# Seven PSUM evacuations of a decoder block's last expert group moved from ScalarE to VectorE, with the orders of all engines written anew

## The chip, the core and the metric

The kernel runs on one core of one Trainium2 chip. The metric is the device time of one execution in microseconds; the figure for a kernel is the median of its runs. One execution per kernel is also profiled, and its times are those of the rows below, counted from the start of its span.

## What is computed

The reference is one decoder layer over x of shape (16, 128, 128) in float32, three residual blocks one after the other:

```python
x = x + rwkv(layernorm(x))                    # time mixing, a scan over 128 steps
x = x + cross_attention(layernorm(x), ctx)    # 16 heads, 77 context rows
# experts: 8 dense experts, gates by entmax over the logits
logits = xt @ Wr + br
gates  = entmax_bisect(logits)                # alpha 1.5
h      = relu(xt @ W1[e] + b1[e])             # 128 -> 512, for every expert
y      = h @ W2[e] + b2[e]                    # 512 -> 128, for every expert
x      = x + sum over e of gates[e] * y[e]
```

Every token goes through all 8 experts, so the experts are the largest part of the matrix work.

## The kernel before

**Staging.** Tokens are worked in groups of batches: groups 0 and 1 hold two batches (256 tokens), groups 2, 3 and 4 four batches (512 tokens). The mixing block runs in eight chunks of two batches. The attention of a group comes ahead of its experts, and the engines overlap the attention of one group with the experts of the group before it. Group 4, the last, has no attention beside it: from its first expert matmul to the end, only expert work is left.

**One expert.** The 512 hidden features are four steps of 128 (FT = 4), so a group has 32 steps "hidden" and 32 steps "down". A step "hidden" is three matmuls into a bank_z (L1405 to L1407: the factors are split into a high and a low part, and three of the four products are taken). ScalarE then reads the bank twice, through relu with the bias: hid_hi (L846) and hid (L850). GpSimd subtracts the two and writes hid_lo (L638). A step "down" is three matmuls of the hidden parts with w2 into bank_y (L1433 to L1435); the four steps of an expert accumulate there. When the fourth has ended, the expert's output is taken from bank_y into yT with the bias added (ScalarE, L870). TensorE turns yT by four transposes into a bank_m (step "gated", L1447), and VectorE multiplies each batch by its gate and adds it to the residual (L1221, four instructions a group of four batches). The last expert of group 4 is split in two halves, so that its second half's work lies beside the first half's (L1424 to L1426, L866).

**What waits for what.** There is one bank_y. The first step "down" of an expert therefore waits until the expert before it has been taken out:

```python
                if s % FT == 0 and n > 0:
                    pe.wait_ge(y_ready, n // FT)
```

yT has two buffers, bank_z two, hid two, hid_hi and hid_lo four. The two banks bank_m are shared by all transposes and small products in the order in which TensorE issues them, and each waits for the one two places earlier to be emptied.

**Gates.** For each group, TensorE computes the logits (step "router", L1385). VectorE then works out entmax in closed form: step "router" (L1164 to L1169), step "support" (12 instructions in a chain, each waiting for the one before, L1178 to L1191, on tiles of at most 256 columns), then a square root on GpSimd (L681) and step "gates" (L1199 to L1205). Only "gated" of this group needs the gates; it cannot run on VectorE before them.

**The order of the work.** Nothing is scheduled at run time. A table PLACES gives, for each engine (SyncE, GpSimd, ScalarE, TensorE, VectorE), each kind of step a list of places; the engine issues its steps by rising place, with the waits that each step writes down. So what stands behind a waiting step on an engine waits too. SyncE issues all DMAs. The steps are named here as kind, group, number: down 4.3 is the fourth down step (the last one of expert 0) in group 4.

Of the kernel before, what the change touches and what calls it, by code (L numbers as in the profile page):

```python
# [106 lines left out]

def chunk_of(i):

    c = max(c for c in range(len(CHUNKS)) if CSTART[c] <= i)  # L110
    return c, i - CSTART[c]


def group_of(i):
# [7 lines left out]
        "load": (0, 3, 6, 9, 13, 14, 16, 17, 18, 22, 23, 31, 33, 34, 35, 38),  # L122
        "replicate": (1, 2, 4, 11, 15, 20, 21, 27, 28, 49, 52, 56, 57, 67, 68, 73),
        "keys": (5, 8, 12, 24, 30, 36, 37, 45, 47, 53, 54, 61, 65, 71, 74, 78),
        "stack": (7, 10, 19, 29, 32, 39, 42, 46, 48, 55, 58, 64, 66, 72, 75, 79),
        "query": (None, 25, 40, 43, 50, 59, 69, 76),
        "ask": (None, 26, 41, 44, 51, 60, 70, 77),
        "store": (62, 63, 80, 81, 82),
# [19 lines left out]
    "scalar": {
        "turn0": (0, 8, 11, 25, 31, 41, 82, 339),
        "key": (1, 14, 21, 36, 68, 232, 293, 346),  # L150
        "value": (2, 10, 15, 38, 78, 265, 314, 358),
        "exp": (3, 4, 5, 6, 18, 20, 26, 27, 30, 37, 39, 40, 61, 62, 72, 73, 79, 80, 124, 161, 255, 264, 266, 273,
            327, 328, 330, 331, 354, 355, 373, 395),
        "receptance": (7, 22, 23, 35, 70, 270, 301, 353),
        "keys": (9, 16, 17, 55, 75, 113, 122, 208, 226, 278, 281, 329, 362, 408, 416, 462),
        "split": (12, 13, 19, 29, 32, 42, 44, 52, 54, 65, 69, 107, 112, 123, 141, 153),
        "turn1": (24, 63, 131, 193, 245, 334, 388, 429),
        "query": (28, 66, 136, 198, 249, 340, 392, 432),
        "scores": (33, 34, 46, 47, 50, 51, 57, 58, 91, 93, 97, 98, 108, 109, 114, 116, 166, 167, 174, 175, 179, 180,
            185, 187, 227, 228, 233, 234, 243, 247, 250, 252, 283, 286, 292, 296, 306, 307, 320, 321, 359, 368, 369,  # L160
            370, 376, 378, 389, 393, 417, 420, 437, 442, 443, 444, 465, 466, 471, 472, 481, 490, 496, 497, 506, 507),
        "turn_probs": (43, 45, 48, 49, 53, 56, 59, 60, 95, 96, 104, 105, 111, 115, 117, 118, 172, 173, 177, 178, 182,
            184, 195, 197, 230, 235, 242, 244, 248, 251, 254, 256, 285, 295, 297, 298, 311, 312, 324, 326, 361, 372,
            374, 379, 381, 382, 391, 401, 428, 440, 441, 449, 453, 454, 468, 470, 478, 480, 485, 498, 504, 505, 509,
            511),
        "turn_heads": (64, 67, 120, 132, 186, 209, 257, 267, 309, 344, 394, 405, 463, 493, 512, 522),
        "turn2": (71, 74, 144, 146, 205, 225, 271, 282, 332, 377, 404, 410, 484, 515, 521, 523),
        "hidden": (76, 77, 81, 83, 84, 85, 90, 92, 94, 103, 106, 110, 119, 121, 125, 130, 133, 134, 135, 142, 143,
# [1337 lines left out]
```

## Time and profile before

| | |
|---|---|
| median of three runs | 357.85 us (357.31 to 359.12) |
| profiled execution | 357.42 us, its span 355.6 us |
| granted TensorE clock, mean over the span | 0.992 |
| busy share of the span: TensorE matmuls | 93% |
| busy share: VectorE, ScalarE, GpSimd | 74%, 80%, 71% |

The span runs from the first to the last instruction of the program; the rest of an execution's time lies around it. A matmul in the trace lasts longer than the distance to the next one's start, since they are pipelined, so the pace is read from the starts. For each instruction the trace tells how long its engine sat idle before it and who ended that wait.

### The profile page before, as it was taken

Reading aid. Unit: us, or ns where it says so; the run is one execution under the profiler, and the core shown is the slowest. Engines: PE = TensorE matmul, PEld = TensorE weight load, DVE = VectorE, ACT = ScalarE, POOL = GpSimd, SP = SyncE. Lnnn points to the kernel's source line nnn. Section 1 sums busy time; section 2 is a strip of 40 time slices with the busy share of each in tenths; the row PEclk is TensorE's granted clock in tenths of the full one; section 3 lists DMA queues with packets and bytes.
Section 4 is the critical chain, followed back from the end, with each engine's and each line's share of the span. In section 5 each row is a group of like instructions: output and inputs, shape, how many; then the busy total and the mean of one; then the engine's idle time right before and its main releaser. Section 6 shows DMA issues by size and latency. Waiting matters only on the chain.

```text
span 355.6 us, 7197 instructions
## 1 busy us (share of the span) xinstructions
PE 330.1 (93%) x2058; PEld 287.8 (81%) x2058; DVE 263.6 (74%) x767; ACT 285.7 (80%) x653; POOL 251.1 (71%) x296
## 2 busy tenths in 40 slices
PE   3686898998989999999999999999999998999995
PEld 2464787898879999998888888888888886888884
DVE  6999999889898887889897867887445425857213
ACT  3345576988989998888988888879888984999993
POOL 2677675976986674666889657867576664899883
PEclk9899999999999999999999999999999999999998
DMA  6547284532511324233015033133011000000000
GB/s 193 119 139 165 72 181 123 132 84 77 146 7 49 99 69 107 53 84 64 3 46 136 21 64 89 23 78 100 30 48 47 0 2 0 1 31 1 3 0 30
DMA packets 32647, 24.16 MB, mean 68 GB/s; under 512 B 23136, under 2 KB 27584, under 8 KB 32608
## 3 DMA queue, kind: packets, MB, share of 16 engines
q1 hardware_dynamic: 32608, 23.70, 26.4%
q8 instruction: 17, 0.28, 0.3%
q14 instruction: 22, 0.18, 0.2%
HBM read 17.67 MB, written 6.01 MB: 67 GB/s over the span
## 4 chain that ended last, share of the span: by engine, by line
PE 69%; POOL 10%; DVE 9%; issue 7%; ACT 4%; DMA 1%; DVEq 0%; POOLq 0%; ACTq 0%
PE bank_z L1405 7%; PE bank_z L1406 7%; PE bank_y L1433 7%; PE bank_z L1407 7%; PE bank_y L1435 7%; PE bank_y L1434 7%; PE bank_o L1354 5%; POOL hid_lo L638 4%; PE bank_m L1337 4%; PE bank_m L1447 3%; PE bank_s L1328 2%; POOL rstd L649 2%; PE bank_o L1358 2%; POOL w_lo L624 2%; PE bank_m L1305 1%
## 5 line engine op out<-in xcount | busy, mean ns | idle before, releaser
L638 POOL TENSOR_TENSOR hid_lo<-hid,hid_hi 128x512 fp32r<-128x512 f32 (+1 forms) x160 | 171.7, 1085 | 54.4 <-ACT hid L850 51.2
L846 ACT ACTIVATE hid_hi<-bank_z,pk 128x512 fp32r<-128x512 f32 (+1 forms) x160 | 96.8, 605 | 13.6 <-PE bank_z L1407 7.0
L850 ACT ACTIVATE hid<-bank_z,pk 128x512 f32<-128x512 f32 (+1 forms) x160 | 96.8, 605 | 0.9 <-POOL hid_lo L638 0.7
L1405 PE MATMUL bank_z<-x_hi,w_lo 128*128 128x512 f32 (+1 forms) x160 | 62.3, 389 | 1.8 <-DVE x_lo L973 1.1
L1433 PE MATMUL bank_y<-hid_hi,w_lo 128*128 128x512 f32 (+1 forms) x156 | 60.1, 385 | 0.3 <-POOL hid_lo L638 0.2
L1221 DVE SCALAR_TENSOR_TENSOR resid<-bank_m,gates,resid 128x128 f32<-128x128 f32 x126 | 36.2, 344 | 27.0 <-PE bank_m L1447 26.5
L1406 PE MATMUL bank_z<-x_lo,w_hi 128*128 128x512 f32 (+1 forms) x160 | 56.1, 351 | 0.0
L1407 PE MATMUL bank_z<-x_hi,w_hi 128*128 128x512 f32 (+1 forms) x160 | 55.9, 349 | 0.0
L1435 PE MATMUL bank_y<-hid_lo,w_hi 128*128 128x512 f32 (+1 forms) x156 | 54.2, 347 | 0.0
L1434 PE MATMUL bank_y<-hid_hi,w_hi 128*128 128x512 f32 (+1 forms) x156 | 54.0, 346 | 0.0
L1122 DVE TENSOR_REDUCE smax<-bank_s 128x4 f32<-128x308 f32 x64 | 29.7, 471 | 17.3 <-PE bank_s L1328 17.2
L1354 PEld LDWEIGHTS bank_o<-vbd,probT 128*128 128x128 f32 x256 | 34.0, 192 | 1.4 <-ACT probT L828 0.2
L1405 PEld LDWEIGHTS bank_z<-x_hi,w_lo 128*128 128x128 f32 x160 | 30.3, 189 | 5.9 <-issue 2.3
L828 ACT ACTIVATE probT<-bank_m 128x256 f32<-128x256 f32 x64 | 27.3, 440 | 8.4 <-PE bank_m L1337 8.0
L1407 PEld LDWEIGHTS bank_z<-x_hi,w_hi 128*128 128x128 f32 x160 | 30.1, 188 | 4.3
L1354 PE MATMUL bank_o<-vbd,probT 128*128 128x18 f32 x256 | 32.7, 248 | 0.0
L1435 PEld LDWEIGHTS bank_y<-hid_lo,w_hi 128*128 128x128 f32 x156 | 29.3, 188 | 4.0
L1433 PEld LDWEIGHTS bank_y<-hid_hi,w_lo 128*128 128x128 f32 x156 | 29.5, 189 | 3.7 <-issue 0.5
L1406 PEld LDWEIGHTS bank_z<-x_lo,w_hi 128*128 128x128 f32 x160 | 30.4, 190 | 2.5
L1434 PEld LDWEIGHTS bank_y<-hid_hi,w_hi 128*128 128x128 f32 x156 | 29.6, 190 | 2.1
L819 ACT ACTIVATE prob<-gaps 128x512 f32<-128x512 f32 x64 | 27.6, 465 | 4.5 <-DVE gaps L1131 4.2
L1131 DVE TENSOR_TENSOR gaps<-bank_s,smax 128x308 f32<-128x308 f32 x64 | 29.7, 474 | 1.2
(147 smaller groups left out, 670.1 us busy)
## 6 DMA issues: line engine op xcount, KB each, us to landing
k_stack<-k_spill SPq DMA_DIRECT2D x16, 308.0 KB, 3.8
w_raw<-w SPq DMA_DIRECT2D x16, 256.0 KB, 3.0
q_stack<-q_spill SPq DMA_DIRECT2D x7, 384.0 KB, 3.5
k_stack<-k_spill SPq DMA_DIRECT2D x16, 154.0 KB, 3.9
q_spill<-q_parts SPq DMA_DIRECT2D x7, 256.0 KB, 2.2
k_spill<-k_parts SPq DMA_DIRECT2D x64, 19.2 KB, 1.7
resid<-x SPq DMA_DIRECT2D x8, 128.0 KB, 3.1
k_spill<-hid SPq DMA_DIRECT2D x3, 308.0 KB, 2.6
```

Source lines behind the costliest of these rows:

```text
L638: nc.gpsimd.tensor_tensor(hid_lo[:, i % HIDS, 0:n], hid[:, i % HS, 0:n], hid_hi[:, i % HIDS, 0:n].bitcast(F32), ALU.subtract).then_inc(hid ...
L846: nc.scalar.activation(hid_hi[:, i % HIDS, 0:n], z, ACT.Relu, bias=bias)
L850: nc.scalar.activation(hid[:, i % HS, 0:n], z, ACT.Relu, bias=bias).then_inc(hid_ready, 1)
L1122: done(st, v.tensor_reduce(smax[:, u % 2, :], s, AX_X, ALU.max))
L1221: ins = v.scalar_tensor_tensor(r, src[:, b * C:(b + 1) * C], gates[:, g % 2, b, e:e + 1], r, ALU.mult, ALU.add)
L1354: ins = mm(outputs()[:, at], probT[:, n % 3, k * P:(k + 1) * P], vbd[:, i % 3, at], start=(q == 0 and k == 0), stop=False)
L1405: mm(z, w1_lo[:, at], hi, start=True, stop=False)
L1406: mm(z, w1_hi[:, at], lo, start=False, stop=False)
L1407: mm(z, w1_hi[:, at], hi, start=False, stop=True).then_inc(z_full, 1)
L1433: mm(y, w2_lo[:, at], hi, start=(s % FT == 0), stop=False)
L1434: mm(y, w2_hi[:, at], hi, start=False, stop=False)
L1435: ins = mm(y, w2_hi[:, at], lo, start=False, stop=(s % FT == FT - 1))
```

## The change

In group 4, the outputs of experts 0 to 6 are taken out of bank_y by VectorE, with one instruction each of 128x512 that adds the bias; ScalarE's instruction for them goes away. Expert 7's two halves and all outputs of groups 0 to 3 stay with ScalarE. The step on VectorE waits for bank_y to be full and for the transposes that last read the same yT buffer. Besides, all five lists of places are new. The sets of steps are otherwise the same.

```diff
+def on_vector(g, e):
+
+    return g == G - 1 and e < E - 1
...
@@ scalar: down
                 e = s // FT
                 i = E * g + e
+                if on_vector(g, e):
+                    return
                 act.wait_ge(y_full, i + 1)
...
@@ vector
+            def down(st):
+                _, g, s = st
+                e = s // FT
+                i = E * g + e
+                dve.wait_ge(y_full, i + 1)
+                wait_full(dve, ("gated", (i - 2) // E, (i - 2) % E))
+                v.tensor_scalar(yT[:, i % 2, 0:tok(g)], bank_y[:, 0:tok(g)], part("b2")[:, e:e + 1], None, ALU.add)\
+                    .then_inc(y_ready, 1)
...
@@ PLACES, vector (the numbered places of the seven new steps among None)
+            None, None, None, None, None, None, None, None, None, None, None, None, None, 453, None, None, None, 456,
+            None, None, None, 457, None, None, None, 460, None, None, None, 462, None, None, None, 464, None, None,
+            None, 467, None, None, None, None),
```

**VectorE, in group 4, from the end of step "support" on.** Before (L1190 and L1191 end "support"; L1221 is "gated 3.7", L1199 begins "gates 4"):

```order
L1190 SCALAR_TENSOR_TENSOR spread<-spread,moments 128x4
L1191 TENSOR_TENSOR spread<-spread,inv 128x4
L1221 SCALAR_TENSOR_TENSOR resid<-bank_m,gates,resid 128x128 x4
L1199 TENSOR_TENSOR mean<-mean,root 128x4
L1200 TENSOR_TENSOR xs<-xs,mean 128x32
```

Now (line numbers of the changed kernel; L1231 is the new step, L1247 the old L1221, here of gated 3.6 and 3.7):

```order
L1207 SCALAR_TENSOR_TENSOR spread<-spread,moments 128x4
L1208 TENSOR_TENSOR spread<-spread,inv 128x4
L1231 TENSOR_SCALAR yT<-bank_y,pk 128x512
L1247 SCALAR_TENSOR_TENSOR resid<-bank_m,gates,resid 128x128 x8
L1231 TENSOR_SCALAR yT<-bank_y,pk 128x512 x2
L1216 TENSOR_TENSOR mean<-mean,root 128x4
```

The output of expert 0 stands behind the whole chain of "support"; gated 3.6, which stood ahead of "support", stands behind it too; the outputs of experts 1 and 2 stand ahead of "gates 4".

**TensorE, in group 4, around the first step down of expert 1 (down 4.4).** Before (L1433 to L1435 are down 4.3, then hidden 4.7 and 4.8, and down 4.4):

```order
L1433 MATMUL bank_y<-hid_hi,w_lo 128x512
L1434 MATMUL bank_y<-hid_hi,w_hi 128x512
L1435 MATMUL bank_y<-hid_lo,w_hi 128x512
L1405 MATMUL bank_z<-x_hi,w_lo 128x512
L1406 MATMUL bank_z<-x_lo,w_hi 128x512
L1407 MATMUL bank_z<-x_hi,w_hi 128x512
L1405 MATMUL bank_z<-x_hi,w_lo 128x512
L1406 MATMUL bank_z<-x_lo,w_hi 128x512
L1407 MATMUL bank_z<-x_hi,w_hi 128x512
L1433 MATMUL bank_y<-hid_hi,w_lo 128x512
```

Now (L1459 to L1461 are down 4.3, L1431 to L1433 hidden 4.7, and then down 4.4):

```order
L1459 MATMUL bank_y<-hid_hi,w_lo 128x512
L1460 MATMUL bank_y<-hid_hi,w_hi 128x512
L1461 MATMUL bank_y<-hid_lo,w_hi 128x512
L1431 MATMUL bank_z<-x_hi,w_lo 128x512
L1432 MATMUL bank_z<-x_lo,w_hi 128x512
L1433 MATMUL bank_z<-x_hi,w_hi 128x512
L1459 MATMUL bank_y<-hid_hi,w_lo 128x512
```

Down 4.4 has moved one hidden step forward. Ahead of this piece, the router of group 4 has moved from behind hidden 4.1 to behind hidden 4.0, and gated 3.7 from ahead of down 4.3 to ahead of hidden 4.3.

**TensorE, near the end.** Before (hidden 4.31, the transposes of expert 6, and the first matmul of down 4.28):

```order
L1405 MATMUL bank_z<-x_hi,w_lo 128x512
L1406 MATMUL bank_z<-x_lo,w_hi 128x512
L1407 MATMUL bank_z<-x_hi,w_hi 128x512
L1447 MATMUL bank_m<-pk,yT 128x128 x4
L1424 MATMUL bank_y<-hid_hi,w_lo 128x256
```

Now (hidden 4.31, then the transposes of experts 5 and 6):

```order
L1431 MATMUL bank_z<-x_hi,w_lo 128x512
L1432 MATMUL bank_z<-x_lo,w_hi 128x512
L1433 MATMUL bank_z<-x_hi,w_hi 128x512
L1473 MATMUL bank_m<-pk,yT 128x128 x8
L1450 MATMUL bank_y<-hid_hi,w_lo 128x256
```

The transposes of expert 5, which stood ahead of down 4.27 and hidden 4.31, now lie between expert 6's last matmul and expert 6's transposes.

## Rows read from the trace of the kernel before

**Rows 1.** The page's first part: busy us, share of the span, instructions.

```profile
PE 330.1 (93%) x2058; PEld 287.8 (81%) x2058; DVE 263.6 (74%) x767; ACT 285.7 (80%) x653; POOL 251.1 (71%) x296
```

**Rows 2.** Busy time by stretch: its length, then each engine's busy us (instructions), clock, DMA.

```profile
0.00:20.00 20.00, 10.56 (x39) 8.09 (x40) 16.43 (x65) 6.86 (x16) 8.41 (x31) 0.91 0.53 142
20.00:40.00 20.00, 14.27 (x71) 10.81 (x69) 19.49 (x49) 9.81 (x27) 16.23 (x20) 1.00 0.63 160
...
300.00:320.00 20.00, 18.95 (x92) 15.70 (x93) 13.19 (x29) 18.09 (x31) 16.15 (x13) 1.00 0.04 14
320.00:340.00 20.00, 20.00 (x97) 16.34 (x96) 9.02 (x23) 18.60 (x31) 17.54 (x15) 1.00 0.01 2
```

**Rows 3.** Timeline of TensorE in group 4: start us, us, what [idle before <-releaser].

```profile
301.05 0.47 PE L1405 MATMUL bank_z<-x_hi,w_lo 128*128 128x512 f32 x1 [1.06 <-DVE x_lo L973]
...
311.30 0.40 PE L1405 MATMUL bank_z<-x_hi,w_lo 128*128 128x512 f32 x1
...
312.01 0.39 PE L1433 MATMUL bank_y<-hid_hi,w_lo 128*128 128x512 f32 x1
```

**Rows 4.** Timeline of VectorE in group 4, steps router and support and what is between.

```profile
303.52 0.19 DVE L1164 SCALAR_TENSOR_TENSOR xs<-bank_m,br_half 128x32 f32<-128x32 f32 x1 [1.70 <-PE bank_m L1385]
...
303.97 0.74 DVE L1169 TENSOR_TENSOR xs<-xs,top 128x32 f32<-128x32 f32 x1
...
305.84 0.42 DVE L1178 TENSOR_TENSOR pair<-xs 128x256 f32<-128x256 f32 x1
306.29 1.41 DVE L1181 SCALAR_TENSOR_TENSOR pair<-pair 128x256 f32<-128x256 f32 x1
...
308.19 0.71 DVE L1183 TENSOR_SCALAR inside<-excess 128x32 f32<-128x32 f32 x1
...
311.45 1.22 DVE L1189 TENSOR_TENSOR spread<-mean,moments 128x4 f32<-128x4 f32 x1
312.70 0.16 DVE L1190 SCALAR_TENSOR_TENSOR spread<-spread,moments 128x4 f32<-128x4 f32 x1
312.90 1.27 DVE L1191 TENSOR_TENSOR spread<-spread,inv 128x4 f32<-128x4 f32 x1
314.08 1.12 DVE L1221 SCALAR_TENSOR_TENSOR resid<-bank_m,gates,resid 128x128 f32<-128x128 f32 x4
```

**Rows 5.** Timeline of GpSimd beside it.

```profile
303.37 9.28 POOL L638 TENSOR_TENSOR hid_lo<-hid,hid_hi 128x512 fp32r<-128x512 f32 x7 [4.22 <-ACT hid L850]
312.85 1.30 POOL L638 TENSOR_TENSOR hid_lo<-hid,hid_hi 128x512 fp32r<-128x512 f32 x1 [0.20 <-ACT hid L850]
...
318.26 1.02 POOL L681 TENSOR_TENSOR root<-spread,half 128x4 f32<-128x4 f32 x1
```

**Rows 6.** Timeline of VectorE: first and last instruction of support in group 3.

```profile
236.68 0.43 DVE L1178 TENSOR_TENSOR pair<-xs 128x256 f32<-128x256 f32 x1
...
241.44 0.16 DVE L1191 TENSOR_TENSOR spread<-spread,inv 128x4 f32<-128x4 f32 x1
```

**Rows 7.** The page's groups: VectorE's widest instruction that reads PSUM; busy, mean ns | idle.

```profile
L1131 DVE TENSOR_TENSOR gaps<-bank_s,smax 128x308 f32<-128x308 f32 x64 | 29.7, 474 | 1.2
```

**Rows 8.** Timeline of VectorE at the end of group 4's attention.

```profile
299.18 0.35 DVE L960 TENSOR_SCALAR xn_attend<-resid,mv,rstd 128x128 f32<-128x128 f32 x1 [0.95 <-POOL rstd L649]
300.50 0.29 DVE L973 TENSOR_TENSOR x_lo<-bank_m,x_hi 128x128 fp32r<-128x128 f32 x1 [0.97 <-ACT x_hi L742]
```

**Rows 9.** Timeline of TensorE near the end, around the transposes of expert 6.

```profile
347.14 0.40 PE L1407 MATMUL bank_z<-x_hi,w_hi 128*128 128x512 f32 x1
347.73 0.63 PE L1447 MATMUL bank_m<-pk,yT 128*128 128x128 f32 x4 [0.19 <-ACT yT L870]
348.11 0.36 PE L1424 MATMUL bank_y<-hid_hi,w_lo 128*128 128x256 f32 x1
```

**Rows 10.** Groups of instructions from 300 us to the end: ScalarE's output instruction.

```profile
L870 ACT ACTIVATE yT<-bank_y,pk 128x512 f32<-128x512 f32 x8 | 5.5, 689 | 0.1
```

**Rows 11.** Timeline of TensorE in the start: the transposes of chunk 1.

```profile
13.86 0.44 PE L1254 MATMUL bank_m<-pk,xn_mix 128*128 128x128 f32 x2 [2.60 <-DVE xn_mix L960]
```

More of the change, by code:

```diff
@@ L121 @@
     "sync": {
[L122 to L128, printed above, removed]
+        "load": (0, 1, 7, 9, 12, 13, 14, 17, 18, 19, 20, 30, 31, 32, 33, 37),
@@ L145 @@
+        "denominator": (4, 14, 20, 30, 74, 110, 129, 145),
+        "split": (6, 10, 13, 15, 16, 18, 19, 22, 24, 25, 38, 43, 44, 51, 60, 70),
+        "stats1": (11, 21, 47, 65, 91, 125, 142, 157),
+        "stats2": (27, 28, 53, 56, 80, 87, 104, 105, 123, 136, 149, 153, 178, 187, 192, 195),
+        "hidden": (31, 32, 33, 34, 35, 36, 37, 39, 40, 42, 45, 46, 48, 49, 50, 52, 54, 55, 57, 58, 59, 61, 62, 63,
[6 rows of a table added]
             224, 225, 226, 227, 228),
-        "support": (41, 77, 114, 164, 207),
+        "support": (41, 75, 115, 164, 204),
@@ L156 @@
[L156 to L161, printed above, removed]
@@ L168 @@
-        "hidden": (76, 77, 81, 83, 84, 85, 90, 92, 94, 103, 106, 110, 119, 121, 125, 130, 133, 134, 135, 142, 143,
[7 rows of a table removed]
-        "down": (86, 87, 88, 89, 99, 100, 101, 102, 126, 127, 128, 129, 137, 138, 139, 140, 148, 149, 150, 151, 157,
[7 rows of a table removed]
+        "turn0": (0, 8, 11, 22, 32, 41, 81, 339),
+        "key": (1, 14, 20, 36, 71, 230, 293, 344),
+        "value": (2, 9, 13, 38, 78, 265, 314, 360),
+        "exp": (3, 4, 5, 7, 18, 19, 23, 25, 33, 37, 40, 42, 53, 60, 67, 70, 80, 82, 128, 161, 262, 264, 267, 268,
+            326, 327, 332, 333, 355, 356, 379, 384),
@@ new lines @@
+        "hidden": (81, 82, 84, 87, 88, 93, 95, 98, 100, 105, 113, 119, 120, 128, 136, 140, 141, 148, 149, 154, 155,
[7 rows of a table added]
+        "router": (85, 167, 332, 493, 623),
+        "down": (91, 92, 94, 97, 102, 106, 107, 108, 116, 125, 132, 133, 143, 144, 145, 152, 157, 159, 164, 165, 170,
[7 rows of a table added]
+        "gated": (135, 151, 156, 166, 176, 205, 228, 230, 250, 275, 293, 318, 334, 346, 351, 366, 379, 395, 406, 429,
+            447, 464, 488, 505, 522, 528, 546, 563, 575, 617, 626, 627, 644, 653, 663, 671, 681, 690, 691, 696),
@@ L262 @@
-        "router": (118, 176, 273, 393, 451),
-        "support": (133, 177, 275, 394, 453),
-        "gates": (149, 203, 285, 405, 455),
-        "gated": (154, 163, 167, 175, 182, 197, 207, 208, 220, 235, 246, 260, 274, 279, 286, 297, 305, 317, 327, 342,
-            358, 367, 390, 398, 406, 407, 412, 424, 428, 450, 452, 454, 456, 457, 458, 459, 460, 461, 462, 463),
+        "stats0": (0, 3, 4, 9, 10, 15, 16, 42),
+        "norm0": (1, 2, 7, 8, 21, 22, 25, 32, 43, 44, 65, 68, 80, 105, 144, 161),
@@ new lines @@
+        "consts": (5,),
+        "maximum": (6, 30, 46, 67, 107, 234, 287, 320),
+        "exponent": (11, None, 12, 13, 36, None, 38, 39, 47, None, 48, 66, 81, None, 82, 93, 113, None, 145, 150,
+            235, None, 244, 249, 298, None, 302, 305, 325, None, 329, 330),
+        "weighted": (14, 41, 72, 99, 120, 253, 310, 349),
+        "scan_den": (17, 49, 73, 101, 151, 254, 312, 351),
+        "scan_num": (18, 50, 91, 115, 178, 258, 314, 360),
+        "numerator": (19, 23, 51, 56, 92, 94, 117, 118, 191, 199, 259, 277, 315, 318, 361, 362),
@@ L267 @@
+        "router": (119, 174, 273, 393, 451),
+        "support": (132, 175, 276, 394, 452),
+        "gates": (146, 212, 286, 403, 458),
+        "gated": (149, 163, 166, 173, 176, 193, 208, 209, 221, 238, 248, 264, 275, 278, 281, 294, 306, 316, 326, 345,
+            359, 370, 387, 398, 404, 405, 413, 424, 431, 449, 454, 455, 459, 461, 463, 465, 466, 468, 469, 470),
+        "down": (None, None, None, None, None, None, None, None, None, None, None, None, None, None, None, None,
[9 rows of a table added]
     },
```

143 lines of the change are left out of this document (66 added, 77 removed), and 80 rows, old and new, of the table PLACES.

## The prediction

> **What bounds the kernel now.** I read the page's engine shares first. TensorE's matmuls are busy 93% of the span, more than ScalarE's 80%, VectorE's 74% and GpSimd's 71% [rows 1], so the first question for each stretch is whether TensorE waits there. The busy time by stretch answers it [rows 2]: in the first 40 us TensorE is busy 10.56 and 14.27 of 20 us while VectorE reaches 19.49 of 20, so the start is VectorE's; between 320 and 340 us TensorE shows 20.00 of 20, with ScalarE at 18.60 and GpSimd at 17.54. The part that the change is about is group 4, from 301 us on. There I read starts, not busy time: from the first expert matmul at 301.05 on, 512-column matmuls start 0.23 us apart ((312.01 - 311.30) / 3 = 0.237 at the place that matters below) [rows 3], and I find no gap in them up to 347.14. ScalarE is nearly full beside it, but TensorE does not wait for it until the very end: at 347.14 the last hidden matmul starts, and the transposes behind it start only at 347.73, released by ScalarE's output instruction yT [rows 9]. So in group 4 each microsecond in which TensorE is made to wait is added to the time, and a microsecond less on ScalarE is worth nothing except at that one place.
>
> **Term 1: ScalarE loses seven instructions.** Seven times 0.69 us [rows 10] is 4.8 us less on ScalarE, all of it beside a gapless TensorE. I cost it at nothing in the body. At the end it gives something: expert 6's transposes started 0.59 us behind the last hidden matmul instead of 0.23 [rows 9], a stall of 0.36 us. Now VectorE takes expert 6's output behind down 4.27, and hidden 4.31 (0.70 us) and expert 5's transposes (0.38 us by the distance 347.73 to 348.11) [rows 9] lie in between, 1.1 us of cover for an instruction of 0.68 us (term 2) and its start. The stall goes: **-0.36**. What is late next is GpSimd's last hid_lo; hidden 4.31 itself now comes 0.4 us earlier, so it stays hidden.
>
> **Term 2: VectorE gets seven instructions of 128x512 from PSUM.** The trace has none. The nearest rows are L1131 with 308 columns at 0.474 us [rows 7] and L973 with 128 columns at 0.29 [rows 8]: 1.0 ns a column, which gives 0.474 + 204 x 0.001 = **0.68 us**. The bounds are 0.47 (the narrower row) and 1.41 us, the longest time that an instruction here shows [rows 4]. VectorE is busy 13.19 and 9.02 of 20 us in group 4 [rows 2], so seven of them fit in time. The question is where they stand.
>
> **Term 3: where the first one stands.** Down 4.4 may start only when expert 0's output has left bank_y. Before, ScalarE did that and was never late. Now the instruction stands on VectorE behind the whole step support. That step took from 305.84 to 312.90 + 1.27 = 314.17, which is 8.33 us for twelve tiny instructions [rows 4]. Most of that is not work: L1190 on a 128x4 tile takes 0.16 us, and L1189 and L1191 on the same tile take 1.22 and 1.27 [rows 4]. The long ones end together with GpSimd's instructions. GpSimd ran seven hid_lo back to back from 303.37, 9.28 / 7 = 1.33 us each, so they end at 306.02, 307.35, 308.67 and so on to 312.65, and the eighth at 314.15 [rows 5]; VectorE's L1181 ends at 307.70, L1183 at 308.90, L1189 at 312.67, L1191 at 314.17 [rows 4]. One instruction gets through at each such edge. L1190 was free only since GpSimd was idle for 0.20 us just then, waiting for ScalarE [rows 5].
>
> When does VectorE get there now? TensorE starts group 4 a little later: gated 3.5 (1.12 us, as the other L1221 rows [rows 4]) now stands between the last norm, which ends at 299.53, and x_lo, which started at 300.50 [rows 8]. So x_lo starts at 300.65, and group 4 is **+0.15** late. The router's logits, one hidden step (0.70) earlier, reach VectorE at 303.52 - 0.70 + 0.15 = 302.97 [rows 4], and L1169 at about 303.4, just ahead of GpSimd's first hid_lo at 303.37 + 0.15 = 303.5, so it should run free. L1178 then starts at 303.6. It and seven more (L1181, L1183, L1185, L1188, L1189, L1190, L1191) each need an edge. The first edge is at 304.8; GpSimd then misses some 0.2 us, since hidden 4.1 is behind the router; seven more edges give 304.8 + 0.2 + 7 x 1.33 = **314.3**. I give L1190 no free pass, for the 0.20 us gap came when ScalarE had the output instruction ahead of a hid, and that is what the change takes away. With the pass it is 313.0. The output instruction ends at 314.3 + 0.68 and the matmul starts some 0.2 us behind (x_lo's end at 300.79 to 301.05 [rows 3, 8] is 0.26): 315.2.
>
> And TensorE? Down 4.4 started at 312.01 with nine hidden and four down steps, the router and two gated steps ahead of it. Now the same stand ahead but for one hidden step, so TensorE is there at 312.01 - 0.70 + 0.15 = 311.46 [rows 3]. It stalls 315.2 - 311.5 = **+3.7 us**, and what is behind it in its queue (down 4.5, hidden 4.8 and all else) waits too. GpSimd can't hide it: it has done its eighth hid_lo and has no ninth.
>
> The bounds of the stall: below, support as fast as in group 3, where it took from 236.68 to 241.60, 4.9 us [rows 6]. From 303.6 that is 308.5, ahead of expert 0's last matmul, so no stall. Above, one more edge, 5.0 us. I take 3.7, since group 4's own rows are the nearest: GpSimd has nothing else to do there and runs without pause.
>
> A second thing about the new instruction: L1183, the same operation (TENSOR_SCALAR) from SBUF, took 0.71 us for 32 columns and ended at a GpSimd edge [rows 4], whereas L1221, which reads PSUM, took its 1.12 us for four at 314.08 beside a running hid_lo [rows 4]. I go by the one that reads PSUM: no waiting for GpSimd. If the operation decided instead, the first one would also wait for GpSimd's root (1.02 us [rows 5]), a stall of 4.7 and a time one microsecond above mine.
> The Trainium skill, page "SBUF — State Buffer", section "Who interferes with whom", says that tensor_scalar can take the port pair shared with GpSimd in its 2-port modes, and that a VectorE instruction with at most one SBUF input outside those modes does not contend. By that the trace's L1183 and L1221 both agree, and the new instruction with its PSUM source should not wait.
>
> Later outputs are not late: behind down 4.7, 4.11 and so on there stand two hidden steps and a gated one, 1.8 us, ahead of the next expert. Gates 4 now begin behind expert 2's output. That leaves gated 4.0 just in time for gated 4.2's bank, with some 0.2 us to spare.
>
> **Term 4: the orders anew.** In the 300 us ahead, the moves are of two places on average. What TensorE does is the same, and from 120 us on it has no gaps to give. In the start VectorE is full [rows 2], and moving its steps doesn't make them fewer. I take 0, with 1.5 us to either side.
>
> **Sum.** 0.15 + 3.7 - 0.36 = +3.5 us on the profiled execution's 357.42, so 360.9. The median of the runs is 0.43 above that execution, and I forecast the median: **361.3 us**. What a measurement can tell from no change is about 0.5%, 1.8 us.
>
> **Rivals.**
> *Support slips through (not slower; 0.15).* VectorE finds GpSimd idle at some edges, as in group 3 [rows 6]: support ends ahead of 311, the stall is none, and the time is 357.85 + 0.15 - 0.36 = 357.6. It decides at an end of support of 310.6, since 0.68 and 0.2 behind it is TensorE's 311.5. Against it: it takes three free passes or more, and GpSimd had one gap in eight.
> *ScalarE was the bound (faster; 0.04).* If matmuls in group 4 were paced by ScalarE (18.6 of 20 us [rows 2]), the 4.8 us taken off it would come back: 357.85 - 4.8 = 353.1 at most. Against it: the even 0.23 us between starts [rows 3] and a ScalarE that waits for TensorE.
> The Trainium skill, page "Trainium Kernel Development and Optimization", section "Performance Expectations", calls matmul busy time a bad measure of how near a kernel is to its limit and weight-load busy time a good one. By that TensorE has room here (16.34 of 20 us of loads from 320 to 340 us); I hold the starts against it.
> *The start gets shorter (0.13).* Norm 0.1 now runs right behind the first maximum, so the wait of 2.60 us for it [rows 11] may go. If all came through: 361.3 - 2.6 = 358.7. Against it: VectorE has no room there, and the steps pushed back are those of chunk 0 that all attention waits for.
> *A second stall (0.10).* Gates 4 take one edge more, gated 4.0 is late, gated 4.2 waits: 361.3 + 1.3 = 362.6. The same time results if the outputs wait for GpSimd.
>
> **The numbers.** My case has 0.58, with 359.3 to 362.8 as its own range (a free pass and a better start, or 1.5 us the other way). The range 357.2 to 363.1 takes in the first rival's 357.6, the third's and the last's, and leaves out some 0.15. Slower by over 0.5% means above 359.6: nearly all of my case and the last rival, 0.66. Within 0.5%: the first rival and most of the third, 0.22. Faster: the second's 0.04, and 0.08 for a shorter start that meets a support that slips through.
>
> **What would show it.** Right: in the changed profile TensorE's first matmul into bank_y of expert 1 shows an idle of 2.4 to 5 us released by VectorE's yT; the support rows end at hid_lo ends, last at about 314; the yT rows last 0.68 us; ScalarE idles. Wrong: support ends by 310.6, or a yT row lasts over 1 us, or TensorE comes to group 4 more than 1.5 us earlier or later than 301.2.

## The result, and the profile after

The changed kernel takes **360.66 us** (median of 8 runs, 359.94 to 361.38), the kernel before beside it 357.84 us (8 runs, 357.31 to 359.12). The ratio is 1.0072, 95% interval 1.0055 to 1.0089: slower by more than 0.5%. The forecast was 361.3 us. The size and the sign came out, but not where the time goes. The profiled execution took 361.2 us, its span 359.4 against 355.6. The eight runs lie in two clumps, four from 359.94 to 360.19 and four from 361.13 to 361.38, and the profiled one is of the upper, while that of the kernel before (357.42) is of its lower clump (six of eight up to 357.93, two at 359.1), so the two traces lie 3.8 us apart and the medians 2.8.

The page's first part, and busy time by stretch (columns as in [rows 2]):

```profile
PE 333.0 (93%) x2058; PEld 288.6 (80%) x2058; DVE 269.7 (75%) x774; ACT 280.9 (78%) x646; POOL 250.9 (70%) x296
...
0.00:20.00 20.00, 12.17 (x49) 9.80 (x50) 16.65 (x66) 7.04 (x16) 8.95 (x32) 1.00 0.49 138
20.00:40.00 20.00, 14.12 (x57) 9.76 (x56) 18.03 (x44) 7.43 (x19) 14.26 (x18) 0.86 0.59 160
300.00:320.00 20.00, 18.57 (x90) 14.39 (x90) 13.10 (x35) 13.21 (x24) 13.59 (x13) 1.00 0.04 14
320.00:340.00 20.00, 20.00 (x96) 16.33 (x95) 9.77 (x23) 16.55 (x28) 17.20 (x14) 1.00 0.00 0
```

Seven instructions have gone from ScalarE to VectorE (653 to 646, 767 to 774). ScalarE is emptier in group 4, and TensorE there is nearly as full as before (18.57 and 20.00 us for 18.95 and 20.00). What differs stands in the second stretch: VectorE, which had 19.49 of 20 us [rows 2], has 18.03, and TensorE's granted clock is 0.86 instead of 1.00.

**Group 4 first**, since the forecast put the loss there. TensorE at the group's start, around down 4.4 (line 1459; 1433 ends a hidden step), and near the end:

```profile
304.77 0.47 PE L1431 MATMUL bank_z<-x_hi,w_lo 128*128 128x512 f32 x1 [1.06 <-DVE x_lo L990]
...
315.05 0.39 PE L1433 MATMUL bank_z<-x_hi,w_hi 128*128 128x512 f32 x1
315.44 0.47 PE L1459 MATMUL bank_y<-hid_hi,w_lo 128*128 128x512 f32 x1
...
350.96 0.39 PE L1433 MATMUL bank_z<-x_hi,w_hi 128*128 128x512 f32 x1
351.19 1.03 PE L1473 MATMUL bank_m<-pk,yT 128*128 128x128 f32 x8
```

Group 4 begins at 304.77 instead of 301.05 [rows 3], which is 3.72 us late. From there to the end of the span it is 54.63 us, where before it was 355.6 - 301.05 = 54.55. So the group as a whole costs 0.1 us, and the 3.7 us are older than it. The stall of down 4.4 is 315.44 - 315.05 less the usual 0.23: **0.16 us, not 3.7**. Near the end the transposes start 0.23 us behind the last hidden matmul instead of 0.59 [rows 9]: the gain of 0.36 us came.

Why there was no stall is in VectorE's and GpSimd's rows, here VectorE's support from its first long instruction on, with the new step (line 1231) behind it:

```profile
307.21 1.45 DVE L1195 TENSOR_TENSOR pair<-xs 128x256 f32<-128x256 f32 x1
308.70 1.55 DVE L1198 SCALAR_TENSOR_TENSOR pair<-pair 128x256 f32<-128x256 f32 x1
...
310.74 0.70 DVE L1200 TENSOR_SCALAR inside<-excess 128x32 f32<-128x32 f32 x1
...
311.57 1.17 DVE L1202 TENSOR_TENSOR inside<-inside,xs 128x32 f32<-128x32 f32 x1
...
313.28 0.69 DVE L1205 TENSOR_TENSOR mean<-moments,inv 128x4 f32<-128x4 f32 x1
314.00 0.16 DVE L1206 TENSOR_TENSOR spread<-mean,moments 128x4 f32<-128x4 f32 x1
314.20 0.16 DVE L1207 SCALAR_TENSOR_TENSOR spread<-spread,moments 128x4 f32<-128x4 f32 x1
314.39 0.16 DVE L1208 TENSOR_TENSOR spread<-spread,inv 128x4 f32<-128x4 f32 x1
314.54 0.75 DVE L1231 TENSOR_SCALAR yT<-bank_y,pk 128x512 f32<-128x512 f32 x1
```

and GpSimd beside them:

```profile
308.67 5.28 POOL L653 TENSOR_TENSOR hid_lo<-hid,hid_hi 128x512 fp32r<-128x512 f32 x4 [0.29 <-ACT hid L865]
314.51 3.80 POOL L653 TENSOR_TENSOR hid_lo<-hid,hid_hi 128x512 fp32r<-128x512 f32 x3 [0.56 <-ACT hid L865]
```

GpSimd's four hid_lo, 5.28 / 4 = 1.32 us each, end at 309.99, 311.31, 312.63 and 313.95. VectorE's long instructions end at 310.25, 311.44, 312.74 and 313.97: one at each edge, or up to 0.26 us behind it, as was read before. But then GpSimd idles for 0.56 us, and the last three instructions, 0.2 us apart, all go through in that one gap. The forecast had each wait for an edge of its own, 1.33 us apart.

The rows also show where the gap comes from. GpSimd waits for ScalarE's hid, and ScalarE had waited for TensorE's hidden 4.5:

```profile
313.16 0.69 ACT L861 ACTIVATE hid_hi<-bank_z,pk 128x512 fp32r<-128x512 f32 x1 [0.85 <-PE bank_z L1433]
```

TensorE's new order has down 4.2 ahead of hidden 4.5 (places 632 and 633; before, hidden 4.5 stood at 631 and down 4.2 at 632), a move that the forecast left out. So hidden 4.5 starts 2.12 us behind hidden 4.4 (312.26 and 310.14), and before it was 1.39 (307.39 and 306.00).

**Then the start**, where the loss is. TensorE between 30 and 42 us (L1308 are the eight matmuls of the first queries; a pair of 256 columns at full clock is one of 0.59 us):

```profile
30.41 0.44 PE L1280 MATMUL bank_m<-pk,xn_mix 128*128 128x128 f32 x2 [1.63 <-DVE xn_mix L977]
31.32 3.56 PE L1308 MATMUL bank_z<-xT,wq 128*96 128x256 f32 x8 [0.47 <-ACT xT L747]
...
37.79 0.41 PE L1354 MATMUL bank_s<-k_stack,q_stack 97*128 97x308 f32 x1 [2.05 <-DVE gaps L1148]
...
38.42 1.06 PE L1291 MATMUL bank_m<-xT,w_now 128*128 128x256 f32 x2
```

The same eight matmuls in the trace of before, and its first expert matmul:

```profile
30.26 1.97 PE L1282 MATMUL bank_z<-xT,wq 128*96 128x256 f32 x8 [0.47 <-ACT xT L732]
...
60.57 0.35 PE L1405 MATMUL bank_z<-x_hi,w_lo 128*128 128x256 f32 x1
```

In the changed kernel TensorE idled 1.63 us, ran at half clock from about 31 us, idled 2.05 us and ran at half clock again at 38.4 to 41.2 us. VectorE waits for what comes of it:

```profile
34.01 0.69 DVE L1099 TENSOR_TENSOR q_stack<-bank_z,q_stack 32x512 fp32r<-32x512 f32 x1 [0.22 <-ACT q_stack L796]
35.55 0.69 DVE L1099 TENSOR_TENSOR q_stack<-bank_z,q_stack 32x512 fp32r<-32x512 f32 x1 [0.85 <-ACT q_stack L796]
...
42.84 0.69 DVE L1001 TENSOR_TENSOR_SCAN mx<-decay_row,k_sb 128x258 f32<-128x258 f32 x1 [0.56 <-ACT k_sb L765]
```

That is 1.63 us of idle on the engine that paces the start. Further on, TensorE waits for VectorE twice before the first expert matmul (the last row):

```profile
59.27 0.30 PE L1397 MATMUL bank_m<-pk,heads 128*128 128x128 f32 x1 [1.62 <-DVE q_parts L1113]
...
63.81 0.33 PE L1280 MATMUL bank_m<-pk,xn_attend 128*128 128x128 f32 x1 [1.40 <-DVE xn_attend L977]
...
65.05 0.35 PE L1431 MATMUL bank_z<-x_hi,w_lo 128*128 128x256 f32 x1
```

The first expert matmul stands at 65.05 us, and at 60.57 before: 4.5 us late. The first scores are 1.2 us late (34.75 against 33.55), the eighth 1.0 (49.82 against 48.78); so 3.4 us more are lost between 50 and 65 us. Between 65 and 301 us some 0.8 us come back.

The wait of 1.62 us has two parts in VectorE's rows, here with GpSimd's beside them (L1162 writes the heads that TensorE turns next, L1113 is "query 1", and "inverse 2.0" stands between them):

```profile
56.57 1.33 DVE L1070 SCALAR_TENSOR_TENSOR tb<-er,tc 128x256 f32<-128x256 f32 x1
...
58.10 0.29 DVE L1162 TENSOR_TENSOR heads<-bank_o,rsum 128x128 f32<-128x128 f32 x1
...
58.77 0.36 DVE L1113 TENSOR_TENSOR q_parts<-bank_m,q_parts 128x256 fp32r<-128x256 f32 x1
```

```profile
56.35 1.27 POOL L639 TENSOR_TENSOR w_lo<-w_raw,w_hi 128x512 fp32r<-128x512 f32 x1 [2.11 <-ACT w_hi L727]
```

The heads are written by 58.39, but the matmul starts at 59.27, behind query 1, which ends at 59.13 and empties the bank. On TensorE the product of query 1 now stands ahead of attended 0.0 (places 69 and 72; before, 70 and 69), and so the next transpose needs query 1's bank. The heads are late themselves: L1070 took 1.33 us beside GpSimd's w_lo, and the same instruction took 0.43 us before (at 53.99, ahead of w_lo at 54.72). What each part costs was not tested.

### The profile page after: what moved, and what is told of

Its sections match the earlier page's. It is cut to its first block, busy times and chain, and to the rows that moved or that the text cites. A ratio compares the mean times of both kernels' runs of the same rounds, so it can differ in the third digit from the quotient of the medians.

```text
span 359.4 us, 7197 instructions
## 1 busy us (share of the span) xinstructions
PE 333.0 (93%) x2058; PEld 288.6 (80%) x2058; DVE 269.7 (75%) x774; ACT 280.9 (78%) x646; POOL 250.9 (70%) x296
## 4 chain that ended last, share of the span: by engine, by line
PE 75%; DVE 15%; issue 4%; POOL 3%; ACT 2%; DMA 1%; DVEq 0%; ACTq 0%; POOLq 0%
PE bank_z L1431 8%; PE bank_y L1459 8%; PE bank_z L1432 8%; PE bank_z L1433 8%; PE bank_y L1461 7%; PE bank_y L1460 7%; PE bank_o L1380 5%; PE bank_m L1363 4%; PE bank_m L1473 4%; PE bank_s L1354 2%; DVE xn_mix L977 2%; PE bank_o L1384 2%; POOL rstd L664 2%; PE bank_m L1331 2%; PE bank_m L1280 1%
## 5 line engine op out<-in xcount | busy, mean ns | idle before, releaser
L861 ACT ACTIVATE hid_hi<-bank_z,pk 128x512 fp32r<-128x512 f32 (+1 forms) x160 | 96.9, 605 | 18.7 <-PE bank_z L1433 13.1
L1431 PE MATMUL bank_z<-x_hi,w_lo 128*128 128x512 f32 (+1 forms) x160 | 63.0, 394 | 1.2 <-DVE x_lo L990 1.1
L1459 PE MATMUL bank_y<-hid_hi,w_lo 128*128 128x512 f32 (+1 forms) x156 | 59.6, 382 | 0.0
L1433 PE MATMUL bank_z<-x_hi,w_hi 128*128 128x512 f32 (+1 forms) x160 | 55.8, 349 | 0.0
L1461 PE MATMUL bank_y<-hid_lo,w_hi 128*128 128x512 f32 (+1 forms) x156 | 54.2, 347 | 0.0
L1247 DVE SCALAR_TENSOR_TENSOR resid<-bank_m,gates,resid 128x128 f32<-128x128 f32 x126 | 36.1, 343 | 12.3 <-PE bank_m L1473 11.6
L1431 PEld LDWEIGHTS bank_z<-x_hi,w_lo 128*128 128x128 f32 x160 | 30.2, 189 | 5.6 <-DVE resid L1247 1.3
L1433 PEld LDWEIGHTS bank_z<-x_hi,w_hi 128*128 128x128 f32 x160 | 30.1, 188 | 4.3
L1459 PEld LDWEIGHTS bank_y<-hid_hi,w_lo 128*128 128x128 f32 x156 | 29.5, 189 | 3.9 <-issue 0.8
L1461 PEld LDWEIGHTS bank_y<-hid_lo,w_hi 128*128 128x128 f32 x156 | 29.3, 188 | 4.0
```

The lines of the kernel that those rows point to most:

```text
L861: nc.scalar.activation(hid_hi[:, i % HIDS, 0:n], z, ACT.Relu, bias=bias)
L1247: ins = v.scalar_tensor_tensor(r, src[:, b * C:(b + 1) * C], gates[:, g % 2, b, e:e + 1], r, ALU.mult, ALU.add)
L1431: mm(z, w1_lo[:, at], hi, start=True, stop=False)
L1433: mm(z, w1_hi[:, at], hi, start=False, stop=True).then_inc(z_full, 1)
L1459: mm(y, w2_lo[:, at], hi, start=(s % FT == 0), stop=False)
L1461: ins = mm(y, w2_hi[:, at], lo, start=False, stop=(s % FT == FT - 1))
```

## Experiments

Two theories stood against each other: the prediction's (a stall in group 4, the orders worth nothing) and one read from the two traces, the start theory (the start loses 4.5 us, group 4 nets zero). In the diffs, PLACES_BEFORE is the table of the kernel before, PLACES that of the change, and listed(engine, table) the engine's steps in that table's order.

### The change cut in two, in time

Every engine issues its steps by one table up to a cut, and then the rest by the other. All four kernels have this form, with other tables and cuts:

```diff
+CUT = {'sync': 27, 'gpsimd': 36, 'scalar': 86, 'tensor': 94, 'vector': 118}
+
 def program(engine):
+    head, tail = listed(engine, PLACES_BEFORE)[:CUT[engine]], listed(engine, PLACES)
+    return head + [st for st in tail if st not in set(head)]
```

**The start undone** (the cut above):

> The changed kernel with the first 65 us undone: every engine issues its steps in the order before up to about hidden 0.4, and from there in the order of the change, with the seven outputs of the last group on VectorE. As predicted (the loss is a stall of 3.7 us in the last group, the orders are worth nothing): 361 us. Start theory, from the two traces (TensorE begins the experts 4.5 us late at 65 us, and 0.8 us of it come back by 300 us; the last group is neutral): 357.0 to 357.9 us.

Measured: 357.75 us, ratio 0.9993 (0.9977 to 1.001). The first expert matmul is at 60.63 us. With the start as before, the whole rest of the change costs nothing that can be measured, the seven outputs on VectorE among it.

**The start alone** (the same cut, the tables exchanged, on_vector returns False):

> The other half of that cut: the order of the change up to about hidden 0.4, then the order before, and all outputs on ScalarE as before. As predicted: 357.8 us. Start theory: 361 to 362.3 us, with hidden 0.0 near 65.0 us on TensorE where before has it at 60.6 us.

Measured: 363.65 us (four runs), ratio 1.0142 (1.0116 to 1.0168), more than either theory expected of it. The first expert matmul is at 65.37 us, and the granted clock was 0.75, 0.50 and 0.72 in the three stretches of 5 us from 30 to 45. By 90 us it is 6.2 us late and stays so. With the order of the change up to the last group as well, the ratio is 1.0061 (the fourth run of this group). So the order of the change behind 65 us gives back a good part when the start is late, and nothing when it is not (the run above). Why is open.

**Group 4 alone** (cut at TensorE's hidden 4.0, PLACES_BEFORE ahead of it, outputs on VectorE):

> The order before until TensorE's hidden 4.0, then the order of the change with the seven outputs on VectorE: the change in the last group alone. As predicted: the first output stands behind support, and a stall of up to 3.7 us before down 4.4, 361 us. Start theory: the last group nets zero, 357.5 to 357.9 us, with a stall before down 4.4 of some 0.4 us and none of 0.36 us before the transposes of expert 6.

Measured: 358.96 us, ratio 1.0017 (0.9997 to 1.0037). The interval reaches from no change to 0.4%. The forecast's mechanism alone would have been 1.009. VectorE's last row of support and the new step, then TensorE at down 4.4 (line 1618):

```profile
311.12 0.16 DVE L1367 TENSOR_TENSOR spread<-spread,inv 128x4 f32<-128x4 f32 x1
311.30 0.75 DVE L1390 TENSOR_SCALAR yT<-bank_y,pk 128x512 f32<-128x512 f32 x1
```

```profile
311.79 0.39 PE L1592 MATMUL bank_z<-x_hi,w_hi 128*128 128x512 f32 x1
312.20 0.47 PE L1618 MATMUL bank_y<-hid_hi,w_lo 128*128 128x512 f32 x1
```

Support ends at 311.28 and the stall is 0.41 - 0.23 = 0.18 us, though TensorE came to group 4 at 301.26, where the forecast had it. So it is not the late start that saved the changed kernel from the stall.

**Group 4 undone** (the same cut, PLACES ahead of it, outputs on ScalarE):

> The order of the change until TensorE's hidden 4.0, then the order before with all outputs on ScalarE. As predicted: 357.8 us. Start theory: 360.7 to 361.2 us, TensorE at the last group's first hidden step near 304.8 us.

Measured: 360.57 us, ratio 1.0061 (1.0038 to 1.0085). That is the changed kernel's time without a single output on VectorE. Its profiled execution took 359.8 us and began group 4 at 303.43. It shows a half clock at 32.5 to 36 us and at 60 us, but none at 38 to 41, and its first expert matmul stands at 63.82, 1.23 us ahead of the changed kernel's profile, on the same orders up to there. So 1.2 us of the 4.5 differ between executions of the same orders, and 3.3 us are common to both.

The four agree: the loss is made ahead of 65 us, by the new orders there.

### What in the start costs

**More filling matmuls.** The kernel has steps "warm", which only keep TensorE busy. Fifteen more in the changed kernel:

```diff
+    if engine == "tensor":
+        at = steps.index(("turn", 1, 0, None) if ("turn", 1, 0, None) in steps else ("turn", 1, 0))
+        steps[at:at] = [("warm", 20 + j) for j in range(7)]
+        at = steps.index(("warm", 9)) + 1
+        steps[at:at] = [("warm", 27 + j) for j in range(8)]
```

> The changed kernel with 15 more idle-filling matmuls on TensorE (step warm, their result is not read): 7 ahead of turn 1.0, where TensorE idles 1.6 us before the first queries, and 8 behind the second scores, where it idles 2.05 us. Clock theory (the granted clock fell to 0.58 to 0.74 at 30 to 35 us and again at 37.5 to 42.5 us, which made the eight query matmuls last 3.56 instead of 1.97 us and left VectorE idle for 0.22 + 0.85 + 0.56 us): the clock stays at 1.00 there, hidden 0.0 near 63.4 us instead of 65.05, 359.0 us. Order theory (what costs is what VectorE issues at 55 to 65 us): 360.7 us, no change.

Measured: 362.94 us, ratio 1.0124 (1.0097 to 1.015): a miss. TensorE in its trace:

```profile
24.02 1.05 PE L1551 MATMUL bank_y<-pk 128*128 128x256 f32 x2
24.87 1.06 PE L1452 MATMUL bank_m<-xT,w_now 128*128 128x256 f32 x2
...
30.08 3.19 PE L1551 MATMUL bank_y<-pk 128*128 128x256 f32 x14
33.10 0.38 PE L1441 MATMUL bank_m<-pk,xn_mix 128*128 128x128 f32 x2
```

Two things. A step "warm" is two matmuls, 0.43 us, so my seven took 3.0 us and overran the gap of 1.6 they were to fill: they delayed the queries themselves. And the granted clock was at half from 24 to 26.6 us, ahead of the place of the edit, where this kernel issues the very instructions of the changed one, which ran them at full clock (24.34, 0.59 us a pair). So the place of a drop in the clock is not set by the order of steps alone. Its cost can be read here: TensorE's L1452 of 29.14 stands at 27.68 in the changed kernel, 1.46 us, of which 0.12 were there at the span's first matmul.

**The order before until 55 us**, then the changed kernel:

```diff
+CUT = {'sync': 27, 'gpsimd': 31, 'scalar': 67, 'tensor': 79, 'vector': 97}
```

> The order before until about 55 us on every engine (VectorE's weigh 0.1, TensorE's warm 18), from there the changed kernel. Order theory: most of the loss is made between 55 and 65 us, so 360.3 us. Clock theory: it is made ahead of 45 us, so 358.0 us.

Measured: 360.63 us, ratio 1.0069 (1.0047 to 1.0091). By the runs' times the order behind 55 us is enough for the whole loss. The profiled execution (361.0 us) doesn't show it all made there. Its first scores are 1.23 us late already (34.78 against 33.55) on the orders of before, with half clock at 15 to 22 us; its first expert matmul is at 63.40 us, 2.83 late, so 1.6 us arise in between, with no half clock from 23 to 300 us. The rest came in group 4, where the clock fell in this execution:

```profile
57.94 0.30 PE L1556 MATMUL bank_m<-pk,heads 128*128 128x128 f32 x1 [1.55 <-DVE resid L1328]
...
306.84 1.90 PE L1632 MATMUL bank_m<-pk,yT 128*128 128x128 f32 x8
```

The eight transposes took 1.03 us in the changed kernel at 307.87. From hidden 4.0 to 4.4 this group took 1.6 us longer than there.

**VectorE's steps from 53 to 66 us put back**, in the changed kernel:

```diff
+    if engine == "vector":
+        steps[97:118] = listed(engine, PLACES_BEFORE)[97:118]
```

> The changed kernel with 21 steps of VectorE alone (those from weigh 0.1 to inverse 2.3, issued at 53 to 66 us) in the order before: norm and turn of the first experts' tokens ahead of norm 0.6.1 and maximum 4. Order theory: hidden 0.0 at 62.5 us instead of 65.05, 358.2 us. Clock theory: no change, 360.7 us.

Measured: 363.11 us, ratio 1.0136 (1.0111 to 1.016): a miss. The first expert matmul came 0.9 us earlier than in the changed kernel (64.14), not 2.5, and that was lost again by hidden 0.8 (74.30 against 72.51); the clock was 0.81 and 0.51 in the stretches from 67.5 to 72.5 us. TensorE's wait before the transpose of the next heads shows why so little was gained:

```profile
59.13 0.30 PE L1555 MATMUL bank_m<-pk,heads 128*128 128x128 f32 x1 [1.42 <-DVE q_parts L1271]
```

VectorE's attended 0.0 stands 0.21 us behind the heads again (58.38 and 58.17), yet 1.42 of the 1.62 us of wait are left, since TensorE's own order still has it need the bank of query 1. **Both edits together**:

> The two edits before this one together: the 15 filling matmuls, and VectorE's 21 steps as before. If both theories hold a part and the parts add: 357 us, level with the kernel before or just below it. If only one of them holds: 358.2 or 359.0 us.

Measured: 365.53 us, ratio 1.02 (1.017 to 1.0231). Two edits that each cost something cost it together.

**One piece of VectorE's order, in the kernel before.** Taking things away from the changed kernel had failed twice, so the suspected piece was put into the other one, alone:

```diff
+    steps = listed(engine, PLACES_BEFORE)
+    if engine == "vector":
+        ahead = [("inverse", 2, 0), ("query", 1), ("weighted", 3)]
+        steps = [st for st in steps if st not in ahead + [("scan_den", 3)]]
+        at = steps.index(("attended", 0, 0))
+        steps[at:at + 1] = ahead + [("attended", 0, 0), ("scan_den", 3)]
```

> The kernel before, with VectorE's steps at 54 to 57 us alone in the order of the change: inverse 2.0, query 1 and weighted 3 ahead of attended 0.0, and scan_den 3 ahead of attended 0.1. Order theory: attended 0.0, which empties the bank that TensorE's next transpose waits for, comes 0.54 + 0.42 us and more behind the heads instead of 0.2 us; TensorE's idle before that transpose grows from 0.26 to about 1.5 us, hidden 0.0 comes 1.3 us late, 359.2 us. Rival: the delay is made up within the start, 357.9 us.

Measured: 358.96 us, ratio 1.0033 (1.0015 to 1.0051). VectorE and then TensorE (1330 is "attended", 1558 the transpose of the next heads):

```profile
55.24 0.29 DVE L1323 TENSOR_TENSOR heads<-bank_o,rsum 128x128 f32<-128x128 f32 x1
55.45 0.54 DVE L1240 RECIPROCAL tc<-tb 128x64 f32<-128x64 f32 x1
56.07 0.42 DVE L1274 TENSOR_TENSOR q_parts<-bank_m,q_parts 128x256 fp32r<-128x256 f32 x1
56.41 0.42 DVE L1194 TENSOR_TENSOR ev<-ex,v_sb 128x256 f32<-128x256 f32 x1
56.74 0.28 DVE L1330 TENSOR_TENSOR resid<-resid,bank_m 128x128 f32<-128x128 f32 x1
```

```profile
57.17 0.30 PE L1558 MATMUL bank_m<-pk,heads 128*128 128x128 f32 x1 [1.55 <-DVE resid L1330]
```

Attended 0.0 starts 1.50 us behind the heads, and TensorE waits 1.55 us for the bank that it empties. Before, it was 0.21 us (the heads at 54.76) and a wait of 0.26:

```profile
54.97 0.28 DVE L1152 TENSOR_TENSOR resid<-resid,bank_m 128x128 f32<-128x128 f32 x1
```

From the first scores to the first expert matmul this kernel takes 28.14 us, before 27.02: 1.1 us, and nothing of it comes back in the 240 us behind. The granted clock was 1.00 from the start of this execution to 355 us, so this cost is the order's alone. It is the cost in the kernel before. In the changed kernel the transpose waits for query 1 and not for attended 0.0 (above), so this run shows what such an order can cost, and not that this piece costs 1.1 us there. The run with the order before until 55 us is the one that has this very wait (1.55 us, ended by resid).

**The filling steps moved.** The change also runs five "warm" steps at 12.2 us. They were taken from there in the changed kernel, and the mirror was made of the kernel before:

```diff
+        early = [("warm", j) for j in range(2, 7)]
+        steps = [st for st in steps if st not in early]
+        at = steps.index(("warm", 9)) + 1
+        steps[at:at] = early
```

> The changed kernel with five of TensorE's filling steps (warm 2 to 6, ten matmuls at 12.2 us) moved from there to behind the second scores, at 35 us. Drop theory: the granted clock falls to half somewhere in the start in any case; the ten matmuls keep it up at 11 to 15 us, where VectorE sets the pace and a drop costs little, and it then falls at 30 to 35 us, where TensorE's queries are waited for. With them gone the drop comes back to 15 to 20 us and leaves 30 to 35 us, hidden 0.0 comes near 63.5 us instead of 65.05, and the time is 359.2 us. Rival, the order of VectorE costs and not the clock: 360.7 us.

Measured: 363.44 us, ratio 1.0145 (1.0105 to 1.0184): a miss. The clock did fall earlier, but it then stayed at half from 17.5 to 30 us (0.50 in each stretch), and the first scores came at 37.08 us.

```diff
+        early = [("warm", j) for j in range(4, 9)]
+        steps = [st for st in steps if st not in early]
+        at = steps.index(("context", 0, 0))
+        steps[at:at] = early
```

> The mirror of the run above: the kernel before, with five filling steps (warm 4 to 8) moved from 34 to 37 us to behind turn 0.1, at 11 us, where TensorE idles 2.6 us; the five are not at 34 us any more. Drop theory: the granted clock does not fall at 15 to 20 us but later, between 24 and 43 us, and the time is 359.3 to 360.5 us. Rival: no change, 357.9 us.

Measured: 359.27 us, ratio 1.0036 (1.0016 to 1.0057). The steps ran at 14.7 us, behind the gap and not in it. TensorE in its trace, and VectorE's first wait behind it:

```profile
14.41 0.44 PE L1441 MATMUL bank_m<-pk,xn_mix 128*128 128x128 f32 x2 [2.60 <-DVE xn_mix L1138]
...
40.19 0.83 PE L1452 MATMUL bank_m<-xT,w_now 128*128 128x256 f32 x2 [3.63 <-ACT er L942]
```

```profile
44.80 0.48 DVE L1300 TENSOR_REDUCE smax<-bank_s 128x4 f32<-128x308 f32 x1 [0.89 <-PE bank_s L1515]
```

The half clock at 15 to 20 us is gone. Instead TensorE, without its filler at 34 us, idles 3.63 us and then runs at 0.66 from 40 to 45 us, where the scores are waited for. The first scores are 0.49 us late, the eighth 2.05, and 2.1 us stay to the end of that execution. Nothing but five filling steps was moved.

### Why support slipped through

**Group 4 alone, with gated 3.7 put back on TensorE** (added to the third run's kernel):

```diff
+    if engine == "tensor":
+        steps.remove(("gated", 3, 7))
+        steps.insert(steps.index(("down", 4, 3)), ("gated", 3, 7))
```

> The last group alone changed, as in the run of that name, but with TensorE's transposes of gated 3.7 where they stood before: ahead of down 4.3 and not ahead of hidden 4.3. Slip theory: those eight transposes ahead of hidden 4.3 made ScalarE and so GpSimd late, and GpSimd's idle of 0.57 us let the last three steps of support through; without it GpSimd runs on without a gap, support ends 1 to 3 us later than 311.28, and down 4.4 waits 1.5 to 3.7 us as was forecast: 359.5 to 361.5 us. Rival (support ends early because gated 3.6 is no longer in the middle of it): support ends at 311.3 as before, 358.4 us.

Measured: 358.81 us, ratio 1.0022 (1.0002 to 1.0041), the same as without the edit. The place of those transposes is not what keeps the stall away. Its profiled execution had a reduced clock at 302.5 to 310 us (0.50 from 305 to 307.5), so GpSimd's gaps there (0.75, 0.56 and 0.76 us) can't be set beside the others. Down 4.2 stands ahead of hidden 4.5 in this kernel too, and ScalarE waits 0.79 us for hidden 4.5; in the run with group 4 alone it waits 0.84 us and GpSimd's gap is 0.57. That all three kernels share this row fits the reading above, that down 4.2's move makes the gap, but no run put down 4.2 back, so it is not shown.

## Why the prediction came out as it did

- **Term 1, the tail (-0.36): right.** The transposes of expert 6 no longer wait. Nothing of ScalarE's other 4.8 us is seen in the time: with the start as before, the run with the outputs on VectorE is at 0.9993, and with the start of the change it is 1.0072 with them and 1.0061 without. In both pairs the orders differ too, so this is the two together.
- **Term 2, the new instruction: mechanism right, size 0.07 us low.** It was to take 0.68 us without waiting for GpSimd; all seven took 0.75 us, the shortest and the longest 1 ns apart (0.751 and 0.752), the first of them beside a running hid_lo. The Trainium skill, page "SBUF — State Buffer", section "Who interferes with whom", has a VectorE instruction with at most one SBUF input stay clear of GpSimd outside the 2-port modes; with that the trace agrees (0.751 us beside the running hid_lo and 0.752 at most elsewhere).
- **Term 3, the start of support: right; the stall: wrong.** L1195 starts 2.44 us behind the group's first matmul; 303.6 against 301.2 was forecast, 2.4. TensorE came to down 4.4 10.5 us behind that matmul; 311.46 less 301.2 is 10.3. The failing step is "seven more edges", eight in all with none given free: five instructions ended with or just behind a hid_lo, and three went through in one idle of GpSimd. Under it lies "GpSimd has nothing else to do there and runs without pause": it paused for 0.56 us, when ScalarE waited for hidden 4.5, which TensorE now issues behind down 4.2. Support ended 9.8 us behind the first matmul, not 13.1, and the stall was 0.16 us for +3.7. The rival "support slips through" is what happened in group 4. It named 357.6 us; the changed kernel with the old start took 357.75, and group 4 alone 358.96. Its point of decision, 9.4 us behind, was missed by 0.4, and a little of the stall is left. It was given 0.15 since it "takes three free passes or more": the passes are not independent, as one gap of 0.56 us holds three instructions that start 0.2 us apart.
- **Term 4, the orders anew (0, plus or minus 1.5): wrong**, by more than its bounds: +3.7 us at group 4 in the profile, and 360.57 against 357.92 in the run that has the new orders without the change of group 4. The failing reason is "in the start VectorE is full, and moving its steps doesn't make them fewer". They don't get fewer, but TensorE waits for some and not for others. Attended 0.0 behind three other steps costs the kernel before 1.1 us, as shown. The clock is read as the second part: before, its half-clock stretch lay at 15 to 19 us, inside the 0.91 of rows 2, where it cost little.
- **The sum** was therefore right by chance: a stall of 3.7 us that was not there, and a loss in the start that was not forecast, 3.7 us in the profile and 2.7 in the runs. The text's own test caught it: TensorE came to group 4 3.6 us later than 301.2.
- **The other rivals.** ScalarE was not the bound. The start did not get shorter: the wait of 2.60 us did go, and the transposes behind it came at 12.03 us for 13.86, but the first queries came at 31.32 for 30.26. No second stall is seen: behind down 4.4 TensorE's starts show no gap up to the last expert.

Open: that the new orders of the first 65 us make the loss is shown; which steps of them do is not. The piece that was tried alone costs about half as much (1.0033 against 1.0072), but in the kernel before. In the changed kernel three things are read from rows and not tested: the exchange of query 1 and attended 0.0 on TensorE, L1070 beside GpSimd's w_lo, and the half clocks at 31 to 41 us, which the runs meant to remove them did not remove cleanly. That down 4.2 ahead of hidden 4.5 makes GpSimd's gap is read and not tested as well. No version was found that beats the kernel before.

## What to carry to other kernels

Before a stall in the last stage is priced, compare where that stage begins: a cheap milestone in each stage (here the first expert matmul and the first matmul of the last group) finds a loss in the orders that no wait near the edit shows. Where one engine is full, ask of each of its steps who waits for it: a step that empties a bank another engine wants is worth more than its length, and three short ones ahead of it lengthened the wait here by 1.3 us. And put a suspected piece alone into the good kernel; taking it out of the changed one, whose other orders were made to go with it, said little here.

## Of the hardware, not expected

- TensorE's granted clock falls to half once or twice ahead of the tail in most of the profiled executions here, at places that move. In the profiles here it was at half at 15 to 20 us (before), at 31 to 35 and 38 to 41 (changed), at 24 to 27 (same instructions up to there), at 40 to 45, at 58 to 65, and at 305 to 308 us in a group where TensorE is full a few microseconds later. A pair of 256 columns then takes 1.06 us instead of 0.59, and starts are 0.43 us apart instead of 0.21. These are the levels 1.2 and 2.4 GHz. The Trainium skill, page "TensorE: Matmul & The Clock Gate", Part 1, has the clock halved while the engine is idle and full again once it has been kept busy; the trace agrees in that an idle of 1.6 to 3.6 us stands ahead of four of these drops (1.63, 2.05, 2.60 and 3.63 us). It is not so for every one: the drop at 24 us had idles of 0.84 and 0.26 us in the 4 us ahead of it, the one at 305 us had 1.06, and an idle of 2.60 us at 12 to 14 us, with the five moved filling steps right behind it, had no drop.
- What one costs depends on who waits: at 24 us 1.3 us of TensorE's time, in group 4 1.6 us, and at 15 to 20 us nothing to be seen: the profiled execution of the kernel before has it there and took 357.42 us, and runs of that kernel whose mean clock was 0.999 took 357.8.
- Filling matmuls are no cure by themselves. Fifteen more did not take the drops away, and five fewer at 12 us left the clock at half for 13 us.
- Of VectorE's instructions that wait for the end of one of GpSimd's, more than one can get through in one gap: 0.56 us let three of 0.16 us pass, in three profiled executions (gaps of 0.56 and 0.57 us).
